# A graph kernel on one core: sorting work dealt out between score groups, two banks for found scores, earlier tile loads, five parts of slots

## The edit

- Five parts of 8, 7, 5, 4 and 4 steps in place of four. The slots grow from 520 to 556 tiles (139 groups in place of 130), and the stores that clear them from 60 to 64.
- `spread_work` reckons 2.6 us for a group and 1.35 us for a pair (3.0 and 1.9 before) and 31 us a step (35 before). Before, steps 9 to 12, 17 to 20 and 25 to 27 hold 11 groups each or a rest of them, steps 12 to 15 and 20 to 23 hold pairs (18 in a full step), and 25 groups and 84 pairs stand after the last step. Now a full step of pairs has 22, and 22 groups and 35 pairs stand after the last step.
- Counting and placing for the next part is dealt out between the groups and pairs of a step (`between`), and is done within the part's steps less two, in place of less three.
- Found scores go to bank 5 and bank 7 in turn (bank 7 alone before); groups then rotate through three banks in place of four.
- The loads of the first three groups of a step are issued before the load of the next step's destination rows.
- The sums over relations run on TensorE behind the step's groups and pairs, not before them.

```diff
--- before.py
+++ after.py
@@ -47,7 +47,7 @@
 RG = 4
 RW = 3 * D
-PART_STEPS = (0, 8, 16, 24, 28)
+PART_STEPS = (0, 8, 15, 20, 24, 28)
 PARTS = len(PART_STEPS) - 1
 PART_COLS = [(KE - GT * PART_STEPS[k + 1], KE - GT * PART_STEPS[k]) for k in range(PARTS)]
 PART_TILES = [-(-(hi - lo + R - 1) // RG) * RG for lo, hi in PART_COLS]
@@ -67,7 +67,7 @@
 NBR = 10
 SUM2 = 4
 SB = 3
-ZW = 1664
+ZW = 1668
 ZN = KS * RW // ZW
@@ -396,10 +396,10 @@
             runs, room = [[] for _ in range(GE + 1)], 0.0
             left = [(k, kind, cost, n) for k in range(PARTS)
-                    for kind, cost, n in (("score", 3.0, PART_TILES[k] // RG), ("pick", 1.9, (PART_COLS[k][1] - PART_COLS[k][0]) // 2))]
+                    for kind, cost, n in (("score", 2.6, PART_TILES[k] // RG), ("pick", 1.35, (PART_COLS[k][1] - PART_COLS[k][0]) // 2))]
             at = 0
             for s in range(GE + 1):
-                room = 35.0
+                room = 31.0
                 while left and s > PART_STEPS[left[0][0] + 1] or left and s == GE:
                     k, kind, cost, n = left[0]
                     take = min(n - at, max(int(room / cost), 0)) if s < GE else n - at
@@ -869,12 +869,12 @@
                 s, q = j % SB, j % 2
                 dve.wait_ge(rel_in[s], 16 * (j // SB + 1))
                 dve.wait_ge(rel["tr"], j + 1)
-                made = bank(2 + j % 4).rearrange("p (k f) -> p k f", f=P)
+                made = bank(2 + j % 3).rearrange("p (k f) -> p k f", f=P)
                 tt(slot_z[q], made[:, :, D:P], slot_w[:, s, :, 0:D], ALU.add).then_inc(rel["z"], 1)
             def rel_score(j):
                 q = j % 2
-                made = bank(2 + j % 4).rearrange("p (k f) -> p k f", f=P)
+                made = bank(2 + j % 3).rearrange("p (k f) -> p k f", f=P)
                 k = part_of(j)
                 at = j * RG - PART_TILE0[k]
                 dve.wait_ge(rel["th"], j + 1)
@@ -882,12 +882,13 @@
                 link(tt(slot_q, slot_z[q], made[:, :, 0:D], ALU.mult), rel["q"], j + 1)
                 v.tensor_reduce(slot_score[k % 2][:, at:at + RG], slot_q, AX.X, ALU.add).then_inc(rel["score"], 1)
-            def rel_some(lo, hi):
+            def rel_some(lo, hi, between):
                 for j in range(lo, hi):
                     if j == lo:
                         rel_z(j)
                     if j + 1 < hi:
                         rel_z(j + 1)
+                    between(j - lo)
                     rel_score(j)
             def lanes_hot(i):
@@ -903,48 +904,60 @@
                 for c in range(2):
                     t = 2 * i_column(k, i) + c
                     after(dve, pick["done"], 2 * i + c)
-                    stt(out=picked[:, 0:n], in0=tile_no[:, 0:n], scalar=tile_of[:, t:t + 1], in1=bank(7)[:, c * KH:c * KH + n],
+                    stt(out=picked[:, 0:n], in0=tile_no[:, 0:n], scalar=tile_of[:, t:t + 1], in1=bank(5 + i % 2 * 2)[:, c * KH:c * KH + n],
                         op0=ALU.is_equal, op1=ALU.mult, accum_out=att[:, t:t + 1]).then_inc(pick["done"], 1)
-            def pick_some(k, lo, hi):
+            def pick_some(k, lo, hi, between):
                 first = pair_of(k, lo)
                 for i in range(first, first + hi - lo):
                     if i == first:
                         lanes_hot(i)
                     if i + 1 < first + hi - lo:
                         lanes_hot(i + 1)
+                    between(i - first)
                     scores_picked(k, i)
-            def follow(s):
-                for kind, k, lo, hi in work_at[s]:
-                    if kind == "score":
-                        rel_some(PART_TILE0[k] // RG + lo, PART_TILE0[k] // RG + hi)
-                    else:
-                        pick_some(k, lo, hi)
-
-            def sort_next(s):
+            def sort_next(s, lo, hi, of):
                 k = step_part(s) + 1
                 if k == PARTS:
                     return
-                first, steps = PART_STEPS[k - 1], PART_STEPS[k] - PART_STEPS[k - 1] - 3
+                first, steps = PART_STEPS[k - 1], PART_STEPS[k] - PART_STEPS[k - 1] - 2
                 n = s - first - 1
                 if n == -1:
-                    for r in range(R):
+                    for r in range(lo * R // of, hi * R // of):
                         count_edges(k, r)
-                if n == 0:
-                    sort_starts(k)
                 if 0 <= n < steps:
-                    for r in range(n * R // steps, (n + 1) * R // steps):
+                    r0, r1 = n * R // steps, (n + 1) * R // steps
+                    for r in range(r0 + lo * (r1 - r0) // of, r0 + hi * (r1 - r0) // of):
                         place(k, r)
-                if n == steps - 1:
+                if n == steps - 1 and hi == of:
                     slots_found(k)
+            def follow(s):
+                n = sum(hi - lo for _, _, lo, hi in work_at[s])
+                done = 0
+                if s < GE and step_part(s) + 1 < PARTS and s - 1 in PART_STEPS:
+                    sort_starts(step_part(s) + 1)
+                for kind, k, lo, hi in work_at[s]:
+                    def between(u):
+                        if s < GE:
+                            sort_next(s, done + u, done + u + 1, n)
+                    if kind == "score":
+                        rel_some(PART_TILE0[k] // RG + lo, PART_TILE0[k] // RG + hi, between)
+                    else:
+                        pick_some(k, lo, hi, between)
+                    done += hi - lo
+                if n == 0 and s < GE:
+                    sort_next(s, 0, 1, 1)
             step_c(0)
             for s in range(GE):
                 if s + 1 < GE:
                     step_c(s + 1)
-                sort_next(s)
                 follow(s)
             follow(GE)
@@ -1234,24 +1247,28 @@
                 after(sp, rel["z"], j - SB + 1)
                 load(slot_w[:, j % SB], slots[:, j * RG:(j + 1) * RG, :], rel_in[j % SB])
-            def load_tiles(s):
+            def load_tiles(s, first):
                 for kind, k, lo, hi in work_at[s]:
                     if kind == "score":
-                        if lo == 0:
+                        if lo == 0 and first:
                             for q in range(2):
                                 sp.wait_ge(c_sent[q], 16 * GT * len(range(q, PART_STEPS[k + 1], 2)))
-                        for j in range(lo, hi):
+                        for j in range(lo, min(lo + SB, hi)) if first else range(lo + SB, hi):
                             load_slots(PART_TILE0[k] // RG + j)
             for s in range(GE):
+                if s > 0:
+                    load_tiles(s - 1, True)
                 if s + 1 < GE:
                     load_hd(s + 1)
                 if s > 0:
-                    load_tiles(s - 1)
+                    load_tiles(s - 1, False)
                 if s + 2 < GE:
                     load_features(s + 2)
-            load_tiles(GE - 1)
-            load_tiles(GE)
+            for s in (GE - 1, GE):
+                load_tiles(s, True)
+                load_tiles(s, False)
             def load_f(g):
@@ -1800,11 +1817,11 @@
                 pe.load(number_regs, tile_reli[0:1, j * RG:(j + 1) * RG])
                 number = [pe.snap(reg, min_val=0, max_val=R - 1) for reg in number_regs]
                 pe.wait_ge(rel["ht"], j + 1)
-                after(pe, rel["q"], j - 3)
+                after(pe, rel["q"], j - 2)
                 flat = rel_sb.rearrange("p r f -> p (r f)")
                 for k in range(RG):
                     at, w = slice(k * P, (k + 1) * P), bass.ds(number[k] * P, P)
-                    ins = matmul(bank(2 + j % 4)[:, at], slot_ht[:, q, at], flat[:, w], start=True, stop=True)
+                    ins = matmul(bank(2 + j % 3)[:, at], slot_ht[:, q, at], flat[:, w], start=True, stop=True)
                 ins.then_inc(rel["tr"], 1)
             pe.wait_ge(loaded, 16 * (N_LOADS + 2))
@@ -1830,9 +1847,9 @@
             def find_scores(k, i):
                 n = PART_TILES[k]
                 pe.wait_ge(pick["hot"], i + 1)
-                after(pe, pick["done"], 2 * i)
+                after(pe, pick["done"], 2 * (i - 1))
                 for c in range(2):
-                    ins = matmul(bank(7)[:, c * KH:c * KH + n], lane_hot[:, i % 2, c * P:(c + 1) * P], slot_score[k % 2][:, 0:n],
+                    ins = matmul(bank(5 + i % 2 * 2)[:, c * KH:c * KH + n], lane_hot[:, i % 2, c * P:(c + 1) * P], slot_score[k % 2][:, 0:n],
                                  start=True, stop=True)
                 ins.then_inc(pick["found"], 1)
@@ -1851,8 +1868,6 @@
                     find_scores(k, i)
             for s in range(GE + 1):
-                if s < GE and s in PART_STEPS and step_part(s) + 1 < PARTS:
-                    relation_totals(step_part(s) + 1)
                 for kind, k, lo, hi in work_at[s]:
                     if kind == "score":
                         if lo == 0:
@@ -1860,6 +1875,9 @@
```

(3 more changed lines are left out.)

## The computation

```python
h_proj = jnp.einsum('nd,rde->rne', h, relation_weight)
t_r = h_proj[etype, src]
h_r = h_proj[etype, dst]
att = jnp.sum(t_r * jnp.tanh(h_r + efeat), axis=-1)
seg_max = jax.ops.segment_max(att, dst, num_segments=N)
att_exp = jnp.exp(att - seg_max[dst])
a = att_exp / jax.ops.segment_sum(att_exp, dst, num_segments=N)[dst]
h_nb = jax.ops.segment_sum(h[src] * a[:, None], dst, num_segments=N)
out = leaky_relu((h + h_nb) @ res_w1.T) + leaky_relu(h * h_nb @ res_w2.T)
```

## Baseline

| | |
|---|---|
| median of 3 runs | 4288.29 us |
| the profiled execution: its own time | 4288.74 us |
| its span | 4287.0 us |
| mean granted TensorE clock | 0.69 |
| GpSimd busy | 2681.4 us (63%) |
| VectorE busy | 2699.3 us (63%) |
| TensorE matmul busy | 1863.1 us (43%) |

### One profiled run, no edit

One profiled execution on the slowest core, in us unless ns is written; L12 is line 12 of the kernel. 1 busy time (PEld: TensorE's weight loads), 2 busy tenths in 40 slices (PEclk: granted clock), 3 DMA queues, 4 the chain that ended last, 5 costly groups with the idle time before them and its releaser, 6 DMA issues.

```text
span 4287.0 us, 38668 instructions
## 1 busy us (share of the span) xinstructions
PE 1863.1 (43%) x10654; PEld 1482.3 (35%) x10654; DVE 2699.3 (63%) x5055; ACT 1356.6 (32%) x2808; POOL 2681.4 (63%) x2705
## 2 busy tenths in 40 slices
PE   5700077888756530000000002553563667566663
PEld 2200056667634320000000002453452556565553
DVE  9959968888899855677662424564662454444442
ACT  0012255655533321111110001201301201787773
POOL 8877787400078876777757777657766100578787
PEclk9955589989867765555555556786786796666665
DMA  6567777766533324333322224423523311121110
GB/s 232 216 234 240 244 225 235 224 208 216 181 117 124 115 78 112 120 109 119 116 73 67 73 74 127 145 57 117 159 63 108 116 34 54 49 63 55 58 59 28
DMA packets 353879, 540.59 MB, mean 126 GB/s; under 512 B 207936, under 2 KB 220074, under 8 KB 353670
## 3 DMA queue, kind: packets, MB, share of 16 engines
q1 hardware_dynamic: 271910, 438.60, 31.3%
q0 software_dynamic: 81760, 99.52, 9.1%
HBM read 271.64 MB, written 270.30 MB: 126 GB/s over the span
## 4 chain that ended last, share of the span: by engine, by line
POOL 42%; DVE 17%; issue 15%; PE 12%; DMA 8%; ACT 4%; SPq 1%; POOLq 0%; DVEq 0%; ACTq 0%
POOL arena L1287 21%; POOL result L1282 8%; POOL work L1287 7%; POOL slot_rows L1282 5%; DMA work<-slot_rows 4%; DMA arena<-in_x 3%; PE banks L1835 3%; PE banks L1807 2%; DVE arena L560 1%; DVE arena L546 1%; DVE spare L906 1%; DVE t_stat L551 1%; DVE t_stat L544 1%; PE banks L1793 1%; PE banks L1826 1%
## 5 line engine op out<-in xcount | busy, mean ns | idle before, releaser
L1282 POOL DMA_INDIRECT result<-work,outi x392 | 475.2, 1212 | 453.1 <-DVE work L994 332.0
L1287 POOL DMA_INDIRECT arena<-input_and_place_by_node,src_i x252 | 313.6, 1245 | 459.7 <-DVE arena L678 385.2
L1282 POOL DMA_INDIRECT slot_rows<-work,dsafe x392 | 390.4, 996 | 227.7 <-issue 151.4
L1287 POOL DMA_INDIRECT arena<-g_by_node_and_edge,m_idx x392 | 435.9, 1112 | 121.2 <-issue 119.2
L1287 POOL DMA_INDIRECT work<-in_x,dsafe x392 | 432.0, 1102 | 117.3 <-issue 62.3
L1287 POOL DMA_INDIRECT arena<-h_by_node_and_edge,m_idx x392 | 404.1, 1031 | 119.5 <-issue 119.5
L603 DVE SCALAR_TENSOR_TENSOR work<-work 128x1024 f32<-128x1024 f32 (+1 forms) x77 | 116.9, 1518 | 294.6 <-ACT work L1608 237.6
L1768 PE MATMUL banks<-last_run,carry 128*128 128x64 f32 x4 | 1.1, 361 | 577.6 <-DVE last_run L825 577.6
L1793 PE MATMUL banks<-ident,work 128*128 128x128 f32 x520 | 108.5, 346 | 319.5 <-DMA work<-slot_rows 226.5
L1685 PE MATMUL banks<-ident,arena 128*128 128x128 f32 x392 | 67.8, 300 | 405.1 <-DMA arena<-in_x 404.3
L1896 PE MATMUL banks<-work,ident 128*128 128x65 f32 x784 | 171.9, 415 | 118.8 <-ACT work L1631 118.8
(11 more groups left out here) (329 smaller groups left out, 6429.0 us busy)
## 6 DMA issues: line engine op xcount, KB each, us to landing
slot_rows<-work SPq DMA_DIRECT2D x60, 832.0 KB
work<-slot_rows SPq DMA_DIRECT2D x130, 384.0 KB, 3.4
arena<-in_x SPq DMA_DIRECT2D x96, 512.0 KB, 5.7
input_and_place_by_node<-arena SPq DMA_DIRECT2D x49, 528.0 KB, 2.7
arena<-input_and_place_by_node SPq DMA_DIRECT2D x49, 512.0 KB
g_by_node_and_edge<-arena SPq DMA_DIRECT2D x49, 512.0 KB, 2.7
h_by_node_and_edge<-arena SPq DMA_DIRECT2D x49, 512.0 KB, 2.7
arena<-x_of_destination SPq DMA_DIRECT2D x56, 448.0 KB, 4.6
```

The lines of the kernel that those rows point to most:

```text
L1282: pool.indirect_dma_start(out=table[:, :], out_offset=bass.IndirectOffsetOnAxis(ap=idx, axis=0), in_=of, in_offset=None, bounds_check=boun ...
L1287: pool.indirect_dma_start(out=to, out_offset=None, in_=table[:, :], in_offset=bass.IndirectOffsetOnAxis(ap=idx, axis=0)).then_inc(signal, 16)
```

## Measured

| | before | after |
|---|---|---|
| median, 10 runs each | 4296.65 us | 4255.37 us |
| range | 4283.57 to 4312.04 us | 4243.01 to 4264.79 us |
| the profiled execution: its own time | 4288.74 us | 4255.67 us |
| its span | 4287.0 us | 4253.9 us |

A forecast was written before the change was run, and what follows sets the result against it. Bound by GpSimd's dealing with VectorE and TensorE beside it, then by leftover score and pick work alone: 4288 - 50 - 100 + 5 = 4143 us, called 4150 for two crowded steps' overrun; range 4095 to 4220.

The forecast's parts named there:

- 100 us less: Work alone after the dealing: 278 us become about 175 (some 45 of backlog, then 10, 60 and 60), 100 us less.
- this term for the dealing only: Picking beside the dealing: two banks take most of the 68.6 us that it waited for TensorE.
- the dealing stretch's 110 us of waits: GpSimd queue, about 2266 to 3362 us: some 110 us are waits, 76.3 of them for the copy of a scanned row.
- I expect 50 of the 110 us back: Dealing stretch: ranks dealt out between groups and two banks win back 50 us of GpSimd's 110 us of waits.
- strongest way to the other side: VectorE falls behind, steps from 9 on each delay the scatters about 7 us more, backlog eats the shorter end: 4300 us.
- The backlog: After the last dealing step: what step 27 has not finished, put at some 45 us.
- the seven last pairs of this part at 10 us: End of the kernel's dealing and picking: 7 pairs left ahead of the last 22 groups and 28 pairs, put at 10 us.
- At clock 0.50 a second bank gives nothing: Pairs at the end: at clock 0.50 a pair took 2.2 us with TensorE always busy, so a second bank gains nothing.
- The cost of four more clearing stores: Early in the kernel: four more stores of zeros cost up to 5 us.

## Looking back

### Why the prediction was wrong

The forecast was 4150 us, from 50 us less in the stretch where GpSimd deals rows into slots and 100 us less in the work that stood behind it. The measured time is 4255 us, 41 us less than before (4297 us). The direction was right and the gain over three times too large. In the profiles the dealing stretch, forecast 50 us shorter, came out 27 us longer (1083 to 1110 us), and the end, forecast 100 us shorter, came out 73 us shorter (285 to 212 us): misses of 77 and 27 us.

**The main cause of the measured gain is the second bank for found scores.** Put into the kernel before, with the groups' three banks that it needs and nothing else, it gives 4252 us, as much as the whole change; taken out of the changed kernel, it leaves 4302 us, the time before. With one bank TensorE finds a pair's scores, waits until VectorE has read them, and VectorE waits in turn: 1.7 us a pair, VectorE busy 13.4 of 20 us. With two, a pair takes 1.3 us and VectorE is busy 19 of 20. In the kernel before this made the dealing 24 us shorter and the end 22 us. The forecast named this term for the dealing only, and left the 56 pairs at the end out of it, because the change was to move them.

**The step that failed: the work moved out of the end was priced at nothing in the dealing stretch.** The forecast said that 278 us of work at the end would become about 175, "100 us less". The end did get shorter, but most of that is not a gain: work that leaves the end goes into steps where VectorE was already the engine that GpSimd waits for. Against the kernel before with only the second bank, the changed kernel has an end that is 51 us shorter and a dealing stretch that is 51 us longer, 1110 for 1059 us. Without the fifth part the changed kernel takes 4265 us, 9 us more, where the shorter end alone would make it some 80. The sum took the dealing stretch's 110 us of waits as GpSimd's slack to be won, and gave the moved groups and pairs no term there. In that stretch VectorE scored 109 groups for 87, picked 140 pairs for 112 and placed 128 ranks for 96, and was busy 605 us for 514. A step of GpSimd lasted 37.2 us where nothing held it; VectorE's scans stood 42 to 52 us apart in ten of the sixteen steps from the eleventh on, and 43 to 53 us in eight of them in the kernel before.

**"I expect 50 of the 110 us back" failed with it.** GpSimd's wait for the copied row rose from 108 to 137 us. (The forecast counted 76.3 us of this wait before; the 31.5 us of the last step, which the profile puts under "issue", were the same wait.) Counted without the 0.3 us that stands before every scatter, the waits fell by 7 us up to step 22, from 60 to 53; in steps 23 to 27, which come behind the two steps of 16 ranks and hold the work that the fifth part brings forward, they rose by 35, from 45 to 80. Dealing ranks out between groups does work as was said: undone in the changed kernel, it costs 43 us (4298 us). There it makes up for what the fifth part and the tighter packing add, 32 more ranks to count and place, 9 more groups and 22 pairs in a step. The forecast's strongest way to the other side, VectorE falling behind by some 7 us more in each step, happened in these five steps only.

**The backlog was sized too small.** About 45 us of unfinished work were put at the last scatter. The last scatter started at 3391 us with some seven groups of one step still to do, one group and 21 pairs of the next: some 25 us, and 45 us of pairs at 2.2 us, about 70. These 21 pairs belong to a part of 88 tiles, and so ran at the slow pace; the sum named that pace, but had the seven last pairs of this part at 10 us, where they took 15.

**"At clock 0.50 a second bank gives nothing" held for the pairs that it was said of,** the last 28: 2.2 us a pair with one bank and with two. It isn't a rule: in the third part of slots, also at 0.50, a pair took 2.0 us with one bank and 1.8 with two. What the forecast did not see is that cutting the slots into smaller parts makes more pairs slow: 28 before, 89 after. Giving the spreading product 112 partitions in all parts brings 4208 us, 48 us less: about 14 us in the third part's pairs, 16 in the fourth's and 20 in the fifth's. The last 28 pairs the forecast had priced slow, so the part of this that it missed is some 30 us; the part sizes of the change, not the bank, bring it on.

**The cost of four more clearing stores** (up to 5 us) isn't visible: VectorE's last row of line 560, in the stage beside them, started at 542.7 us for 542.0.

What stays open: how much the new packing numbers, the dealing out of ranks and the earlier tile loads are worth in the old schedule of four parts. With four parts and all the rest of the change the kernel takes 4265 us, and the kernel before with the second bank alone 4252 us. Their ratios to before, 0.9896 to 0.9941 and 0.9874 to 0.9938, overlap: there the three together show no gain beyond the bank's, and each alone was not run.

### What to carry to other kernels

Work moved from a tail into a stage that runs beside another engine is only free if the engine that does it has room there: add its time to that engine's step and compare with the step of the engine it runs beside, before the tail is counted as won. Where two engines hand a small result back and forth, look at both engines' busy shares in a window of that work alone: when neither is full, as here with 13.4 and 13.8 of 20 us, try a second buffer before any reordering: alone it gave here as much as the whole change. And when a size is cut, check the pace of every product in it: the pairs whose spreading product spanned 56 partitions did less work than those with 112 and took longer.

### What the runs showed of the hardware

- TensorE stayed at its lower clock, 0.50 granted (1.2 GHz), while the profile, which models the ends of matmuls, had it busy 20 of 20 us in a window, and more than 59 of 60 us over whole stretches of 28 pairs, with spreading products over 56 partitions by 128 columns and finding products of 88 columns; it was at 1.00 (2.4 GHz) with 98 partitions and 132 columns, where it was busy 18.1 of 20. The Trainium skill, "TensorE: Matmul & The Clock Gate", section "What's actually happening", gives the lower rate to an idle or cold array and the full rate to a busy one; by this trace, an array that the profile shows busy without a gap stayed at the lower.
- Both sizes made a difference to the granted clock. With 70 partitions, going from 104 to 144 columns took the clock from 0.50 to 1.00 and a pair from 1.8 to 1.3 us; with 56 partitions, 144 and 132 columns did not. With 112 partitions and 88 columns the pairs started at 0.50 and ended at 1.00.
- At the same clock of 0.50 and the same widths, 92 matmuls went through in 20 us with 112 partitions in the spreading product, and 73 with 56, though one spreading matmul took 459 and 458 ns (a finding matmul, 128x88 in both, 404 and 443). The Trainium skill, the same page, section "Why this matters for your kernels", says that a single product over few rows takes as long as one over 128; the two means agree. That a stream in which they alternate with products over 128 partitions is slower was found here; why isn't shown. The page's section "The mechanism" says that weight loads overlap running matmuls only when their row groups differ. That might bear on it, and no run here tests it.
